# Two more products from rounded parts, and another order of the rounding of mix's columns, in a two-layer adaptive FFN kernel

### What does this kernel compute?

```python
def layer0(x):
    y = einsum('bti,oi->bto', x, W) + b + 2.0 * lora(x, lora_As[m], lora_Bs[m])   # m: one slot per batch
    gates = softmax(keep_top2(y @ Wr.T))                                          # 4 experts
    return sum_e(gates * einsum('ter,eor->teo', einsum('tf,erf->ter', y, A), B)) * 4.0

def layer1(x):
    y = einsum('bsi,boi->bso', x, weight[ids])                  # 512x512 per batch
    result = einsum('bnd,od->bno', y, W_base) + b_base
    route = top2_normalised(softmax(y @ W_gate.T))              # 8 experts
    h = einsum('bnd,erd->bner', y, A)                           # rank 16
    return result + einsum('bner,eor->bno', h * route, B)

x = x + layer0(x)
x = x + layer1(x)
```

### Which lines change?

The last 256 mix columns of batch 0, and the second half of the contraction of y for batches 0 and 2, become products of rounded parts; ScalarE and VectorE make those parts at new places in their order. Mix's tail is cast ahead of the first part and GpSimd's subtraction of the first part waits for VectorE's of the tail. The load and rounding of the bias row go to an earlier place. The waits for LoRA weights go by batch instead of by pair, and the first half of batch 3's narrow product goes ahead of `q0_lora(0)`.

```diff
+    HALF = {0: 1, 2: 0}
-        lora_in = [sem(f"lora_in{j}") for j in range(NP)]
+        lora_in = [sem(f"lora_in{b}") for b in range(NB)]
...
@@ SyncE
             load_x(3)
+            sp.wait_ge(pads_set, 7)
+            for row in (U0, U0 + 32):
+                sp.dma_start(biasf[row:row + 1], bias1_dram).then_inc(bias1_in, 16)
             load_cond(0)
...
@@ GpSimd
             pool.wait_ge(hw0_ready, 6)
+            pool.wait_ge(mix1_lo[1], 1)
             for c in range(2):
-                pool.wait_ge(mix1_hi, c + 1)
+                pool.wait_ge(mix1_hi, c + 2)
...
@@ ScalarE
+            rest = slice(K // 2, K)
+            def half_high(b):
+                act.wait_ge(cond1_in[b], 16)
+                copy(cond1h[HALF[b]][:, rest], cond1f[b][:, rest]).then_inc(half_hi, 1)
+            def half_x_high(b):
+                act.wait_ge(x1T_ready, 2 if b == 0 else 6)
+                copy(x1h[HALF[b]][:, rest], xT[:, b, rest]).then_inc(half_x_hi, 1)
...
             hw0T_copy(0)
+            act.wait_ge(bias1_in, 32)
+            copy(up0b[U0:2 * U0], biasf[U0:2 * U0]).then_inc(bias1_hi, 1)
             act.wait_ge(up0_lo, 1)
             copy(up0b[0:U0], up0l[0:U0]).then_inc(up0b_lo, 1)
+            half_high(0)
+            half_x_high(0)
             h0_copy(1)
...
             yT_copy(0)
+            act.wait_ge(mix1_in[1], 16)
+            mix_hi(slice(K * CA, K * M1))
             act.wait_ge(mix1_in[0], 16)
             mix_hi(slice(0, K // 2 * CA))
             mix_hi(slice(K // 2 * CA, K * CA))
-            act.wait_ge(mix1_in[1], 16)
-            mix_hi(slice(K * CA, K * M1))
             hw0T_copy(1)
             hw0T_copy(2)
+            copy(yTh[0][:], yT_ps[:].rearrange("p (k t) -> p k t", k=K)).then_inc(yT0_hi, 1)
             y_copy(1)
-            act.wait_ge(bias1_in, 32)
-            copy(up0b[U0:2 * U0], biasf[U0:2 * U0]).then_inc(bias1_hi, 1)
+            half_high(2)
             act.wait_ge(up1_in, 16)
             copy(up1h[:], up1f[:]).then_inc(up1_hi, 1)
+            half_x_high(2)
             exp1(0)
...
@@ VectorE
+            def half_low(b):
+                n = list(HALF).index(b) + 1
+                ks = slice(K // 2, K)
+                h, l = cond1h[HALF[b]][:, ks], x1h[HALF[b]][:, ks]
+                dve.wait_ge(half_hi, n)
+                TT(cond1l[HALF[b]][:, ks], cond1f[b][:, ks], h.bitcast(fp32), ALU.subtract).then_inc(half_lo, 1)
+                dve.wait_ge(half_x_hi, n)
+                TT(x1l[HALF[b]][:, ks], xT[:, b, ks], l.bitcast(fp32), ALU.subtract).then_inc(half_x_lo, 1)
...
             hw0T_low(0)
+            dve.wait_ge(bias1_hi, 1)
+            at = slice(U0 + 32, 2 * U0)
+            TT(up0b[at], biasf[at], up0b[at].bitcast(fp32), ALU.subtract).then_inc(bias1_lo, 1)
             x1_early(0)
             x1_early(1)
             own(1)
+            half_low(0)
             cond_lo(1, 0)
             cond_lo(1, 1)
             x_lo(1)
             route0(1)
-            dve.wait_ge(mix1_hi, 3)
+            dve.wait_ge(mix1_hi, 1)
             tail = slice(K * CA, K * M1)
             TT(mix1l[:, tail], mix1f[:, tail], mix1h[:, tail].bitcast(fp32), ALU.subtract).then_inc(mix1_lo[1], 1)
             hw0T_low(1)
             hw0T_low(2)
+            dve.wait_ge(yT0_hi, 1)
+            TT(yTl[0][:], yT_ps[:].rearrange("p (k t) -> p k t", k=K), yTh[0][:].bitcast(fp32), ALU.subtract
+               ).then_inc(yT0_lo, 1)
             x1_pair(1)
             route1(0)
+            half_low(2)
             dve.wait_ge(up1_hi, 1)
             TT(up1l[:], up1f[:], up1h[:].bitcast(fp32), ALU.subtract).then_inc(up1_lo, 1)
-            dve.wait_ge(bias1_hi, 1)
-            at = slice(U0 + 32, 2 * U0)
-            TT(up0b[at], biasf[at], up0b[at].bitcast(fp32), ALU.subtract).then_inc(bias1_lo, 1)
...
@@ TensorE, y_plain
+                if half and b in HALF:
+                    p, n = HALF[b], list(HALF).index(b) + 1
+                    pe.wait_ge(half_hi, n)
+                    pe.wait_ge(half_x_hi, n)
+                    for k in range(K // 2, K):
+                        mm(y_ps[b][:], x1h[p][:, k], cond1h[p][:, k], start=False, stop=False)
+                    pe.wait_ge(half_lo, n)
+                    for k in range(K // 2, K):
+                        mm(y_ps[b][:], x1h[p][:, k], cond1l[p][:, k], start=False, stop=False)
+                    pe.wait_ge(half_x_lo, n)
+                    for k in range(K // 2, K):
+                        last = mm(y_ps[b][:], x1l[p][:, k], cond1h[p][:, k], start=False, stop=k == K - 1)
+                    last.then_inc(y_done, 1)
+                    return
...
@@ TensorE, the sequence
             q0_batch(2, range(2, 4))
+            q0_batch(3, range(0, 2))
             q0_lora(0)
-            for b in range(3, 6):
+            q0_batch(3, range(2, 4))
+            for b in range(4, 6):
                 q0_batch(b)
...
             pe.wait_ge(mix1_in[1], 16)
-            mix_plain(0, 1)
+            pe.wait_ge(yT0_hi, 1)
+            pe.wait_ge(mix1_lo[1], 1)
+            h, l = mix_part(mix1h, 1), mix_part(mix1l, 1)
+            for k in range(K):
+                mm(outB_ps[0], yTh[0][:, k], h[:, k], start=k == 0, stop=False, skip_group_check=True)
+                mm(outB_ps[0], yTh[0][:, k], l[:, k], start=False, stop=False, skip_group_check=True)
+            pe.wait_ge(yT0_lo, 1)
+            for k in range(K):
+                mm(outB_ps[0], yTl[0][:, k], h[:, k], start=False, stop=k == K - 1, skip_group_check=True)
```

More of the change, by code:

```diff
@@ L148, in adaln_ffn_kernel @@
         loraB_pad = sem("loraB_pad")
-        leftA_ready = [sem(f"leftA_ready{j}") for j in range(NP)]
+        leftA_ready = [sem(f"leftA_ready{b}") for b in range(NB)]
         loraB_ready = [sem(f"loraB_ready{u}") for u in range(2)]
@@ L184, in adaln_ffn_kernel @@
         yTf_ready = sem("yTf_ready")
+        half_hi = sem("half_hi")
+        half_lo = sem("half_lo")
+        half_x_hi = sem("half_x_hi")
+        half_x_lo = sem("half_x_lo")
+        yT0_hi = sem("yT0_hi")
+        yT0_lo = sem("yT0_lo")
         y_done = sem("y_done")
@@ L209, in load_lora @@
             eng.dma_start(lora[:, b], lora_dram[bass.ds(s, 1)].rearrange("s p n -> p (s n)")
-                          ).then_inc(lora_in[b // 2], 16)
+                          ).then_inc(lora_in[b], 16)
         @block.sync
@@ L251, in _ @@
             sp.dma_start(up1f[:], up1_dram).then_inc(up1_in, 16)
-            sp.wait_ge(pads_set, 7)
-            for row in (U0, U0 + 32):
-                sp.dma_start(biasf[row:row + 1], bias1_dram).then_inc(bias1_in, 16)
             load_cond(2)
@@ L317, in h0T_copy, with left_A @@
                 copy(h0T[u][0:ROWS[u]], h0T_ps[0:ROWS[u]]).then_inc(h0T_ready, 1)
[L319 to L324, removed]
+            def left_A(b):
+                act.wait_ge(lora_in[b], 16)
+                at = slice(0, R) if b % 2 == 0 else slice(R + Q0, 2 * R + Q0)
+                copy(left[:, :, b // 2, at], lora[:, b, 0:K * R].rearrange("p (k r) -> p k r", k=K)
+                     ).then_inc(leftA_ready[b], 1)
             left_A(0)
+            left_A(1)
             left_fold(0)
-            left_A(1)
+            left_A(2)
+            left_A(3)
             h0_copy(0)
             h0T_copy(0)
-            left_A(2)
+            left_A(4)
+            left_A(5)
             def cond_hi(b, half):
@@ L393, in _ @@
             copy(up0h[:], up0f[:]).then_inc(up0_hi, 1)
-            left_A(3)
+            left_A(6)
+            left_A(7)
             hw0T_copy(0)
+            act.wait_ge(bias1_in, 32)
+            copy(up0b[U0:2 * U0], biasf[U0:2 * U0]).then_inc(bias1_hi, 1)
             act.wait_ge(up0_lo, 1)
             copy(up0b[0:U0], up0l[0:U0]).then_inc(up0b_lo, 1)
+            half_high(0)
+            half_x_high(0)
             h0_copy(1)
@@ L458, in lora_B @@
                 b0, b1 = UNIT[u]
-                for j in range(b0 // 2, b1 // 2):
-                    dve.wait_ge(lora_in[j], 32)
+                for b in range(b0, b1):
+                    dve.wait_ge(lora_in[b], 16)
                 at = LB[u] + b0 * R
@@ L702, in q0_batch @@
                 pe.wait_ge(x_in[b // 2], 16)
-                pe.wait_ge(leftA_ready[b // 2], 2)
+                pe.wait_ge(leftA_ready[b], 1)
                 for k in ks:
```

### What did one profiled run look like?

How to read it: one execution, slowest core, us unless ns; L and a number is a source line. 1 busy time by engine, 2 the same in 40 slices (tenths; PEclk the granted TensorE clock), 3 DMA queues, 4 the chain that set the end, 5 groups by cost and what they waited for, 6 DMA issues and landing times.

```text
span 95.3 us, 1680 instructions
## 1 busy us (share of the span) xinstructions
PE 89.6 (94%) x566; PEld 79.4 (83%) x566; DVE 61.7 (65%) x172; ACT 39.0 (41%) x79; POOL 8.4 (9%) x15
## 2 busy tenths in 40 slices
PE   5999899999997699999999999999999999999970
PEld 5999889954864695699899889989988998999960
DVE  0004048357978786899995989678678774358460
ACT  0054243158299262802950781474178013231200
POOL 7400000000019920000000000000000000000000
PEclk9999999999999999999999999999999999999999
DMA  3999999999999920079964810100020020020006
GB/s 28 360 357 330 391 398 414 415 418 427 405 425 418 402 112 3 0 241 392 313 268 165 347 48 0 75 35 0 0 110 0 7 110 0 0 110 3 0 9 211
DMA packets 5774, 18.46 MB, mean 194 GB/s; under 512 B 644, under 2 KB 1924, under 8 KB 4742
## 3 DMA queue, kind: packets, MB, share of 16 engines
q1 hardware_dynamic: 4180, 16.20, 44.6%
q10 hardware_dynamic: 1586, 2.16, 6.3%
HBM read 16.26 MB, written 2.10 MB: 193 GB/s over the span
## 4 chain that ended last, share of the span: by engine, by line
PE 89%; DVE 4%; ACT 3%; issue 1%
PE bank L842 8%; PE bank L844 8%; PE bank L843 8%; PE bank L706 8%; PE bank L766 7%; PE bank L779 6%; PE bank L786 5%; PE bank L688 4%; PE bank L693 4%; PE bank L836 4%; PE bank L782 3%; ACT mix1h L360 3%; PE bank L789 2%; PE bank L755 2%; DVE mix1l L643 2%; PE bank L756 2%
## 5 line engine op out<-in xcount | busy, mean ns | idle before, releaser
L566 DVE TENSOR_TENSOR cond1l<-cond1f,cond1h 128x1024 fp32r<-128x1024 f32 x12 | 14.5, 1222 | 3.3 <-ACT cond1h L340 3.3
L842 PE MATMUL bank<-mix1h,yTh 128*128 128x256 f32 (+1 forms) x52 | 16.2, 312 | 0.0
L844 PE MATMUL bank<-mix1h,yTl 128*128 128x256 f32 (+1 forms) x52 | 16.1, 309 | 0.0
L843 PE MATMUL bank<-mix1l,yTh 128*128 128x256 f32 (+1 forms) x52 | 16.0, 308 | 0.0
L340 ACT CAST cond1h<-cond1f 128x1024 fp32r<-128x1024 f32 x12 | 12.6, 1047 | 0.3 <-DMA cond1f<-cond_dram 0.3
L381 ACT ACTIVATE ex<-lg,top 128x8 f32<-128x8 f32 x8 | 2.4, 301 | 22.6 <-DVE top L502 22.6
L843 PEld LDWEIGHTS bank<-mix1l,yTh 128*128 128x128 f32 x52 | 9.8, 189 | 0.0
L842 PEld LDWEIGHTS bank<-mix1h,yTh 128*128 128x128 f32 x52 | 9.8, 189 | 0.0
L844 PEld LDWEIGHTS bank<-mix1h,yTl 128*128 128x128 f32 x52 | 9.8, 188 | 0.0
L706 PE MATMUL bank<-left,xT 128*128 128x84 f32 x64 | 8.1, 276 | 0.3 <-issue 0.3
L706 PEld LDWEIGHTS bank<-left,xT 128*128 128x128 f32 x64 | 7.6, 191 | 0.7 <-issue 0.5
(11 more groups left out here) (100 smaller groups left out, 176.7 us busy)
## 6 DMA issues: line engine op xcount, KB each, us to landing
cond1f<-cond_dram SPq DMA_DIRECT2D x8, 1024.0 KB, 7.6
xT<-xT_dram SPq DMA_DIRECT2D x4, 512.0 KB, 5.6
xn<-xn_dram SPq DMA_DIRECT2D x4, 512.0 KB, 9.3
out_dram<-out_sb ACTq DMA_DIRECT2D x7, 256.0 KB, 2.0
mix1f<-mix_dram SPq DMA_DIRECT2D x1, 784.0 KB, 10.3
head<-head_dram SPq DMA_DIRECT2D x1, 512.0 KB, 4.4
mix1f<-mix_dram SPq DMA_DIRECT2D x1, 512.0 KB, 11.1
head<-head_dram SPq DMA_DIRECT2D x1, 392.0 KB, 3.5
```

What stands on the lines that cost most here:

```text
L566: TT(cond1l[p][:, ks], cond1f[b % 3][:, ks], cond1h[p][:, ks].bitcast(fp32), ALU.subtract).then_inc(cond1_lo, 1)
L842: mm(ps, yTh[b % 2][:, k], h[:, k], start=k == 0, stop=False, skip_group_check=True)
L843: mm(ps, yTh[b % 2][:, k], l[:, k], start=False, stop=False, skip_group_check=True)
L844: return mm(ps, yTl[b % 2][:, k], h[:, k], start=False, stop=k == K - 1, skip_group_check=True)
```

### How fast was the old version?

| | before |
|---|---|
| median of 3 runs | 97.06 us |
| the profiled execution: time, span | 97.07 us, 95.3 us |
| PE busy, share of the span, instructions | 89.6 us, 94%, 566 |
| DVE busy | 61.7 us, 65%, 172 |
| ACT busy | 39.0 us, 41%, 79 |
| POOL busy | 8.4 us, 9%, 15 |
| granted clock of TensorE | 1.0 |

### What was predicted before the run?

The prediction took TensorE, never waiting from about 42 us, to bound the kernel. Its terms, 1.36 us (gap) + 0.30 (mix columns) + 0.34 (batch 2's half), gave 2.0 us less: 95.0 us, range 94.5 to 95.9.

### What happened to the run time?

New time over old: 0.9868, so faster.

The kernel after took 0.9868 times the time of before (95% interval 0.9829 to 0.9908), about 1.3 us less; I had forecast 2.1 us less, and the time is above my range's upper end. The profiled execution of after is the one of 96.18 us.

What follows compares the result with a forecast made beforehand.

Steps and rivals of the forecast that it cites:

- the sign: Whole kernel: faster with chance 0.94, within 0.5% with 0.03, slower with 0.03.
- the 2.17 us: VectorE's subtraction of mix's tail, 1024 columns: its length was put down to GpSimd's own subtraction, which overlapped it.
- The terms before 34 us: TensorE ahead of batch 2's y: 1.36 us from the gap, 0.30 from rounded mix columns, 0 from batch 0's half.
- the gap: TensorE at 30.5 us, deltas of batches 2 and 3 waiting for hw0T's low part: nearly all of 1.36 us back.
- the rounded mix columns: Mix products on TensorE: 12 passes of 0.12 us, 1.43 against 1.73 us, so 0.3 us less.
- Batch 0's rounded half: Batch 0's y: same TensorE saving, but VectorE's extra 1.6 us about fills its 1.49 us idle time; counted 0.
- The step that failed: Batch loop: TensorE never waits from about 42 us, so whatever reaches the loop earlier reaches the end earlier.
- the rounded half of batch 2: Batch 2's y on TensorE: 6 passes of 0.23 us, 1.38 against 1.72 us, so 0.34 us less.

### Why the forecast had the sign right and the size wrong

**The main cause of the gain.** The 1.3 us (ratio 0.9868; 1.0 us between the spans of the two profiled executions) come from the order in which mix's columns are rounded. Before, TensorE stood still for 1.36 us ahead of the deltas of batches 2 and 3: VectorE had first to subtract the tail of mix, began that late, and took 2.17 us for it. With the tail cast first and GpSimd's subtraction put behind VectorE's, that operation took 1.21 us from 28.04 us on, and the wait was gone. This order alone, in the kernel before, gave a ratio of 0.9862 [0.9843, 0.9881], all of the gain; the rest of the change with the old order kept a wait of 1.55 us and was not faster than before (1.0078).

**The two subtractions beside each other.** The prediction put the 2.17 us down to GpSimd. That held. In the trace of before GpSimd's two halves took 1861 and 2844 ns (shortest and longest of the two):

```profile
L287 POOL TENSOR_TENSOR mix1l<-mix1f,mix1h x2: 1861/2352/2844, 28.1 to 29.9; 128x784 fp32r<-128x784 f32 x2
```

The first half ran from 28.12 to 29.98 us. VectorE's subtraction, started at 28.90, ended at 31.07, 1.1 us after it, about its length without GpSimd (1.2 us); GpSimd's second half then took 2.84 instead of 1.86 us. These times are those of two operations of which each in turn stands while the other works. The Trainium skill's page "SBUF — State Buffer", section "Who interferes with whom", says that a VectorE instruction with two SBUF inputs contends with a GpSimd instruction that reads SBUF, over a pair of ports that it calls an exclusive lock. This case's traces agree, with 1.21 us apart from GpSimd against 2.17 us beside it.

**The terms before 34 us.** From the hw0 transposes to the start of y of batch 2, 1.36 us for the gap and 0.30 us for the rounded mix columns were forecast, 1.66 together; 1.76 us were measured (7.23 to 5.47). Batch 0's rounded half was counted as 0, since VectorE's rounding for it would just fill an idle time; it did, and the subtraction behind it began at 22.05 instead of 21.97 us. The hw0 transposes came 0.17 us earlier (28.35 to 28.18), which says little: in two more kernels with the same work ahead of them they came at 27.81 and 28.42 us. TensorE stood 1.93 us ahead of before when it began y of batch 2, at 33.65 us.

**The step that failed.** The prediction said that from 42 us on TensorE waits for nothing, so that what arrives earlier at the batch loop ends earlier, and it counted the rounded half of batch 2 as 0.34 us of TensorE's time and nothing else. But an earlier TensorE asks VectorE for the same results earlier, and VectorE got 1.64 us of subtractions for that half (1.22 + 0.42) and 0.69 us for batch 0's y, and lost only the 0.69 us of the bias row there. From 29.5 to 45.1 us it was busy for 15.09 of 15.60 us and became the engine whose results come last, so that TensorE had to wait. From the start of y of batch 2 to the transpose of its result TensorE took 11.60 us instead of 10.68: 0.92 us longer, where 0.34 us less had been forecast. That is a miss of 1.26 us in the stretch, and 1.0 us was left of the 1.93. With batch 2's half made plain again, which gives TensorE 0.34 us more work by the count of passes, the kernel was not slower: 95.45 to 95.65 us, ratio 0.9837. Nor did the 0.34 us come where GpSimd held VectorE up less: with the cast of hw0T to hw0Tb moved to ScalarE the stretch took 10.77 us with the rounded half, VectorE being busy for 14.19 of 14.70 us, and 10.70 us with a plain one; with the rounded half and the old order of mix's rounding it took 10.62 us, only 0.06 less than before.

**What filled VectorE besides.** 1.19 us of its busy time there was no work. GpSimd's subtraction, moved later by the new order, and its cast of hw0Tb fell into the routing of batch 0, whose two comparisons of 64 columns took 0.58 and 1.06 us instead of 0.22 and 0.23. The prediction used this very hold to explain the 2.17 us, and did not ask where GpSimd's 4.8 us (3.73 + 1.03) would lie next. With the cast moved to ScalarE the second comparison fell to 0.23 us and the stretch from 11.60 to 10.77 us; 0.83 us each. The time of that kernel (95.52 to 96.58 us) does not show it: in the profiled execution the last stores took 3.5 us instead of 2.0, and why the others were no faster is not known.

**Where the hold costs and where not.** With the order alone, the same comparison took 1.06 us too and the stretch 10.70 us, as in before: VectorE was idle for 1.4 us in it. With both off VectorE's queue, batch 2's half plain and the cast on ScalarE, it was also 10.70 us, and the ratio 0.9813 [0.978, 0.9847], near the 0.9837 of the kernel without the half alone. So the 0.92 us came from neither the rounding nor the hold by itself, but from both in one queue (each stretch read in one execution).

**What stays open.** What the rounded mix columns and batch 0's half are worth in time: 0.9837 with them, batch 2 plain, against 0.9862 without them has intervals that overlap. In the new order VectorE's subtraction of the tail both began 0.86 us earlier and took 0.96 us less; whether the earlier cast or GpSimd's later start alone would have ended the wait was not tried, nor were the waits by batch and the earlier bias row by themselves. Why the rounded products with the old order were 0.3 to 1.2% slower than before is not known either: both stretches were a little shorter in their trace.

### What carries over to other kernels?

When a change ends a wait of the bounding engine, take the busy and idle time of the next engine in the stretch that follows, shortened by the gain, before counting the gain to the end: here VectorE was idle for 2.2 of 15 us, and 1.64 us of rounding and 1.19 us of being held up went into them. An operation that is moved because it disturbs one neighbour may disturb the next; look up what runs where it will lie. Half a batch of y from rounded parts saves TensorE 0.34 us by its passes and costs VectorE 1.64 us, so find those 1.64 us of idle time on VectorE first.

### What did the runs show of the hardware that was not expected?

- A 64-column comparison with both inputs in SBUF took 1.06 us beside a GpSimd cast of 1.03 us, and 0.23 us with that cast moved away: here the shorter operation paid the whole rest of the longer one. A pair of additions to x, with one input from PSUM, took 1.28 us beside GpSimd's subtraction and 1.27 us without it.
- One packet of 0.02 MB of an instruction queue during the last two stores went with landings of 3.4 to 3.5 us in the three traces that have it there; in the five others they landed in 1.9 to 2.0 us. That is more than most of the differences tried in this study. The three are of kernels with batch 2's rounded half, and only one trace of such a kernel, the first of after, is without the packet. That the packet delays the stores is inferred from their standing together, and why it comes then is not known.
